# A graph attention layer on one core: VectorE converts all chunks of the first two adjacency tiles, takes three of four rows in every even normalise group, and makes the prologue's row statistics in halves

### What does this kernel compute?

```python
h  = jnp.maximum(_layernorm(x, axis=-1), 0.0)
wh = jnp.matmul(h, weight).reshape(n, H, OUT_PER_HEAD)
logit_parent = jnp.einsum('nhf,hf->nh', wh, a_src)
logit_child  = jnp.einsum('nhf,hf->nh', wh, a_dst)
e   = leaky_relu(logit_parent[:, None, :] + logit_child[None, :, :], 0.2)
att = softmax(where(adj[..., None] > 0, e, -9e15), axis=1)
out = x + einsum('njh,jhf->nhf', att, wh).reshape(n, -1)
```

### Which lines change?

VectorE converts all four chunks of tiles 0 and 1, and all of them inside the prologue; ScalarE begins with tile 2. In even groups VectorE normalises three of the four rows and ScalarE one; odd groups stay at two and two. Each piece's row statistics are made in two halves, unrolled, with the normalising of the piece before around them. SyncE asks for tile 2 in two halves, behind the table's first and second piece, and for tile 3 behind the third piece instead of behind the mean row. ScalarE's loop over group pairs is unrolled, and its square root for the next piece moves into a pair. Two waits ahead of the kernel's last reductions are dropped.

```diff
@@ -53,7 +53,8 @@
     SET = TILES // PIECES
     GROUP = 4
     GROUPS = TILES // GROUP
-    BY_VECTOR = 2
+    BY_VECTOR = (3, 2)
+    EARLY = 2
     BANK = 512
 
     CHUNK = 2048
@@ -344,16 +345,25 @@
 
             return LISTS * i + r - lag, (r - lag) % LISTS, i + (r - lag) // LISTS
 
-        def chunks_of(t, q, taken):
-
-            return t * len(taken) + taken.index(q) + 1
+        def is_early(t):
+            return isinstance(t, int) and t < EARLY
+
+        def by_vector(t, q):
+
+            if is_early(t):
+                return t * CHUNKS + q + 1
+            return EARLY * CHUNKS + (t - EARLY) * len(VECTOR_CHUNKS) + VECTOR_CHUNKS.index(q) + 1
+
+        def by_scalar(t, q):
+
+            return (t - EARLY) * len(SCALAR_CHUNKS) + SCALAR_CHUNKS.index(q) + 1
 
         def wait_edges(eng, t, q):
 
-            if q in VECTOR_CHUNKS:
-                wait(eng, edges_by_vector, chunks_of(t, q, VECTOR_CHUNKS))
+            if is_early(t) or q in VECTOR_CHUNKS:
+                wait(eng, edges_by_vector, by_vector(t, q))
             else:
-                wait(eng, edges_by_scalar, chunks_of(t, q, SCALAR_CHUNKS))
+                wait(eng, edges_by_scalar, by_scalar(t, q))
 
         def is_tile(t):
             return not isinstance(t, int) or 0 <= t < TILES
@@ -387,30 +397,32 @@
                              x_rows[:, k * TURNS:(k + 1) * TURNS, :, :].rearrange("p c a d -> p c (a d)")) \
                     .then_inc(x_landed[k], 16)
 
-            def load_tile(turn, a):
+            def load_tile(turn, a, chunks=range(CHUNKS)):
                 t, b = turn * TURN + a, a % 2
-                for q in range(CHUNKS):
+                for q in chunks:
                     s = b * CHUNKS + q
 
-                    if q in VECTOR_CHUNKS:
-                        wait(sp, edges_by_vector, chunks_of(t - 2, q, VECTOR_CHUNKS))
+                    if is_early(t - 2) or q in VECTOR_CHUNKS:
+                        wait(sp, edges_by_vector, by_vector(t - 2, q))
                     else:
-                        wait(sp, signs_taken, chunks_of(t - 2, q, SCALAR_CHUNKS))
+                        wait(sp, signs_taken, by_scalar(t - 2, q))
                     sp.dma_start(adj_ring[:, s:s + 1, :], adj_rows[:, one(turn), a, q * CHUNK:(q + 1) * CHUNK]) \
                         .then_inc(adj_landed[s], 16)
 
             load_tile(0, 0)
             load_tile(0, 1)
             for k in range(PIECES):
-                if k == 1:
-                    load_tile(0, 2)
+                if k in (1, 2):
+                    load_tile(0, 2, range(2 * k - 2, 2 * k))
+                if k == 3:
+                    load_tile(0, 3)
                 sp.wait_ge(group_staged, SET // GROUP * (k + 1))
                 sp.dma_start(table_rows[:, k * TURNS:(k + 1) * TURNS, :, :].rearrange("p c a r -> p c (a r)"),
                              near_all[:, k * SET:(k + 1) * SET, :].rearrange("p (c a) r -> p c (a r)", a=TURN)) \
                     .then_inc(table_sent, 16)
             sp.wait_ge(mean_staged, 1)
             sp.dma_start(table[MEAN_ROW:MEAN_ROW + 1, :], mean_stage[:]).then_inc(mean_sent, 16)
-            for a in range(3, TURN):
+            for a in range(4, TURN):
                 load_tile(0, a)
             with sp.Fori(1, BITS) as turn:
                 for a in range(TURN):
@@ -530,7 +542,7 @@
             def normalise(g, u):
 
                 wait(act, group_turned, g - 1)
-                for a in range(BY_VECTOR, GROUP):
+                for a in range(BY_VECTOR[u], GROUP):
                     t = GROUP * g + a
                     done = nc.scalar.activation(normed[u][:, a, :], x_all[:, one(t), :].squeeze(1), ACT.Identity,
                                                 bias=shift[:, one(t)], scale=rstd[:, one(t)])
@@ -546,7 +558,7 @@
 
             def keep_positive(t, b, q):
 
-                act.wait_ge(signs_taken, chunks_of(t, q, SCALAR_CHUNKS))
+                act.wait_ge(signs_taken, by_scalar(t, q))
                 nc.scalar.activation(edge[b][:, q * CHUNK:(q + 1) * CHUNK], edge[b][:, q * CHUNK:(q + 1) * CHUNK],
                                      ACT.Relu).then_inc(edges_by_scalar, 1)
 
@@ -563,41 +575,27 @@
                 nc.scalar.activation(parent[:, bass.ds(GROUP * g, GROUP), :].rearrange("p (k a) h -> p k a h", k=2),
                                      projected(u)[:, :, :, ROW:AUG], ACT.Copy).then_inc(group_staged, 1)
 
-            def group_pair(i, last=False):
-                relu_group(2 * i + 1, 1)
-                normalise(2 * i + 3, 1)
-                stage_group(2 * i, 0)
-                relu_group(2 * i + 2, 0)
-                if not last:
-                    normalise(2 * i + 4, 0)
-                stage_group(2 * i + 1, 1)
-
             deviation(0)
             act.wait_ge(shift_made, 1)
             normalise(0, 0)
             normalise(1, 1)
             relu_group(0, 0)
             normalise(2, 0)
-            for k in range(1, PIECES):
-                deviation(k)
-                act.wait_ge(shift_made, k + 1)
-                if k == 2:
-                    for q in SCALAR_CHUNKS:
-                        take_sign(0, 0, 0, q)
-                for i in range(2 * k - 2, 2 * k) if k == 1 else ():
-                    group_pair(i)
-                if k > 1:
-                    with act.Fori(2 * k - 2, 2 * k) as i:
-                        group_pair(i)
-            group_pair(GROUPS // 2 - 2, last=True)
+            for i in range(GROUPS // 2 - 1):
+                k, starts = divmod(2 * i + 4, SET // GROUP)
+                relu_group(2 * i + 1, 1)
+                normalise(2 * i + 3, 1)
+                stage_group(2 * i, 0)
+                relu_group(2 * i + 2, 0)
+                if starts == 0 and k < PIECES:
+                    deviation(k)
+                    act.wait_ge(shift_made, k + 1)
+                if k < PIECES:
+                    normalise(2 * i + 4, 0)
+                stage_group(2 * i + 1, 1)
             relu_group(GROUPS - 1, 1)
             for u in range(2):
                 stage_group(GROUPS - 2 + u, u)
-            for q in SCALAR_CHUNKS:
-                keep_positive(0, 0, q)
-            for q in SCALAR_CHUNKS:
-                take_sign(1, 1, 0, q)
-                keep_positive(1, 1, q)
 
             def keep_begin(t, b):
                 act.wait_ge(begin_summed, t + 1)
@@ -699,12 +697,10 @@
                                     ALU.add).then_inc(w_aug_made, 1)
 
 
-            def row_stats(k):
+            def row_stats(k, half):
                 dve.wait_ge(x_landed[k], 16)
-                with dve.Fori(k * SET // 8, (k + 1) * SET // 8) as i:
-                    for r in range(8):
-                        nc.vector.bn_stats(stats[:, one(8 * i + r), :].squeeze(1),
-                                           x_all[:, one(8 * i + r), :].squeeze(1)).then_inc(stats_made, 1)
+                for t in range(k * SET + half * SET // 2, k * SET + (half + 1) * SET // 2):
+                    nc.vector.bn_stats(stats[:, t, :], x_all[:, t, :]).then_inc(stats_made, 1)
 
             def row_variances(k):
                 of = slice(k * SET, (k + 1) * SET)
@@ -733,7 +729,7 @@
             def normalise(g, u):
 
                 wait(dve, group_turned, g - 1)
-                for a in range(BY_VECTOR):
+                for a in range(BY_VECTOR[u]):
                     t = GROUP * g + a
                     done = nc.vector.tensor_scalar(normed[u][:, a, :], x_all[:, one(t), :].squeeze(1),
                                                    mean[:, one(t)], rstd[:, one(t)], ALU.subtract, ALU.mult)
@@ -744,28 +740,36 @@
                 for q in chunks:
                     s = b * CHUNKS + q
                     dve.wait_ge(adj_landed[s], 16 * before + 16)
-                    if q == VECTOR_CHUNKS[0]:
+                    if q == VECTOR_CHUNKS[0] and not is_early(t):
                         wait(dve, words_packed, t - 1)
                     nc.vector.tensor_scalar(edge[b][:, q * CHUNK:(q + 1) * CHUNK], adj_ring[:, s, :], 0.0, None,
                                             ALU.is_gt).then_inc(edges_by_vector, 1)
 
+            def normalise_pair(i):
+                for u in range(2):
+                    normalise(2 * i + u, u)
+
             for k in range(PIECES + 1):
-                if k < PIECES:
-                    row_stats(k)
-                    row_variances(k)
-                if k == 1:
-                    dve.wait_ge(shift_made, k)
-                    normalise(0, 0)
-                    normalise(1, 1)
                 if k > 0:
                     dve.wait_ge(shift_made, k)
-                    with dve.Fori(max(1, (k - 1) * SET // GROUP // 2), k * SET // GROUP // 2) as i:
-                        for u in range(2):
-                            normalise(2 * i + u, u)
+                    normalise_pair(2 * k - 2)
+                if k > 2:
+                    convert(k - 3, k - 3, 0, (2,) if k == 3 else (1,))
```

(18 more changed lines are left out.)

### Where does the old version spend its time?

The page is one execution under the profiler, slowest core; times in us unless marked ns, Lnnn a source line. Parts: engine busy times, 40 slices in busy tenths (PEclk is TensorE's granted clock), DMA queues, the critical chain, the costliest instruction groups (busy, mean ns, idle before and its releaser), DMA issues.

```text
span 775.4 us, 12750 instructions
## 1 busy us (share of the span) xinstructions
PE 563.2 (73%) x2710; PEld 367.9 (47%) x2757; DVE 670.4 (86%) x2670; ACT 561.6 (72%) x679; POOL 453.2 (58%) x397
## 2 busy tenths in 40 slices
PE   0586578777787778777777777877778777877775
PEld 0572235444454444455445444545445444445544
DVE  8835899989989988998999998999899898899875
ACT  1799987777777876777776876778777787677610
POOL 3002576666665766667666576667665776666661
PEclk9989788878887887887887887887888788788876
DMA  8987999999999999999999999999999999999820
GB/s 327 412 305 292 417 411 411 413 416 415 414 413 415 416 416 413 414 415 416 415 414 414 419 412 416 415 414 416 415 414 414 415 415 416 414 415 415 331 56 20
DMA packets 53315, 299.09 MB, mean 386 GB/s; under 512 B 11071, under 2 KB 12735, under 8 KB 20530
## 3 DMA queue, kind: packets, MB, share of 16 engines
q1 hardware_dynamic: 41010, 281.36, 88.6%
q0 software_dynamic: 12288, 17.55, 6.4%
HBM read 298.78 MB, written 8.52 MB: 396 GB/s over the span
## 4 chain that ended last, share of the span: by engine, by line
PE 33%; DMA 31%; DVE 13%; ACT 11%; issue 9%; POOL 1%; DVEq 1%; ACTq 0%; SPq 0%; POOLq 0%
DMA adj_ring<-in_adj_dram 31%; PE words L1211 13%; PE summed L1248 8%; ACT edge L544 5%; PE words L1200 4%; DVE edge L749 3%; ACT edge L550 3%; DVE work L933 3%; PE small L1233 2%; PE summed L1245 2%; PE summed L1249 2%; DVE work L867 1%; DVE share_more L921 1%; PE words L1173 1%; DVE work L937 1%
## 5 line engine op out<-in xcount | busy, mean ns | idle before, releaser
L496 POOL DMA_INDIRECT near_all<-table,index x320 | 369.8, 1156 | 161.2 <-issue 161.2
L1211 PE MATMUL words<-edge,eye_bits 128*128 128x512 bf16 x978 | 265.5, 410 | 10.4 <-ACT edge L550 5.7
L544 ACT ACTIVATE edge<-adj_ring 128x2048 bf16<-128x2048 f32 x128 | 243.7, 1905 | 6.6 <-DMA adj_ring<-in_adj_dram 5.4
L550 ACT ACTIVATE edge<-edge 128x2048 bf16<-128x2048 bf16 x128 | 244.4, 1910 | 4.0
L1211 PEld LDWEIGHTS words<-edge,eye_bits 128*128 128x128 bf16 x1024 | 102.7, 114 | 147.7 <-issue 64.9
L749 DVE TENSOR_SCALAR edge<-adj_ring 128x2048 bf16<-128x2048 f32 x128 | 158.0, 1235 | 8.6 <-DMA adj_ring<-in_adj_dram 8.6
L502 POOL DMA_INDIRECT near_all<-table,index x64 | 76.5, 1196 | 143.9 <-issue 109.2
L1233 PE MATMUL small<-child_more,work 128*128 128x44 f32 x128 | 29.9, 327 | 152.1 <-DVE work L867 152.1
L1248 PE MATMUL summed<-work,eye 128*128 128x128 f32 x640 | 127.9, 373 | 1.2 <-DVE work L937 1.2
L1248 PEld LDWEIGHTS summed<-work,eye 128*128 128x128 f32 x640 | 118.3, 279 | 1.4 <-DVE work L937 1.4
L1233 PEld LDWEIGHTS small<-child_more,work 128*128 128x128 f32 x128 | 23.3, 228 | 156.5 <-DVE child_more L861 156.5
(11 more groups left out here) (103 smaller groups left out, 765.8 us busy)
## 6 DMA issues: line engine op xcount, KB each, us to landing
adj_ring<-in_adj_dram SPq DMA_DIRECT2D x256, 1024.0 KB, 18.7
near_all<-table,index POOLq DMA_INDIRECT x384, 5.6
table<-near_all SPq DMA_DIRECT2D x4, 1056.0 KB, 5.2
x_all<-in_x_dram SPq DMA_DIRECT2D x4, 1024.0 KB, 10.2
out_dram<-x_all SPq DMA_DIRECT2D x3, 1024.0 KB, 17.9
out_dram<-x_all SPq DMA_DIRECT2D x1, 512.0 KB, 23.3
out_dram<-x_all SPq DMA_DIRECT2D x1, 256.0 KB, 2.0
out_dram<-x_all SPq DMA_DIRECT2D x4, 64.0 KB, 1.6
```

Of the source, the lines that this page charges most:

```text
L496: pool.indirect_dma_start(near[k][:, s, :], None, table, bass.IndirectOffsetOnAxis(ap=index[k][:, s:s + 1].bitcast(U32), axis=0), bounds_c ...
L544: nc.scalar.activation(edge[b][:, q * CHUNK:(q + 1) * CHUNK], adj_ring[:, b * CHUNKS + q, :], ACT.Sign) \
L550: nc.scalar.activation(edge[b][:, q * CHUNK:(q + 1) * CHUNK], edge[b][:, q * CHUNK:(q + 1) * CHUNK], ACT.Relu).then_inc(edges_by_scalar, 1)
L1211: done = nc.tensor.matmul(words[b][:, h * BANK:(h + 1) * BANK], eye_bits[:, c, :], edge[b][:, at:at + BANK], start=False, stop=(c == BITS ...
```

### What were the times without the change?

| what | value |
|---|---|
| time, median of 3 runs | 778.25 us (777.6 to 778.36) |
| the profiled execution: time, span | 777.24 us, 775.4 us |
| busy share of the span | VectorE 86%, TensorE 73%, ScalarE 72%, GpSimd 58% |
| share of 16 DMA engines, plain queue / gather queue | 88.6% / 6.4% |
| moved | 299.09 MB, mean 386 GB/s |

### What was predicted before the run?

Transfers were taken to bound the main loop; filling the prologue's idle transfer time was worth at most 11.1 us, data and arithmetic coming some 10 us earlier, counted as 9 for bubbles: 769.0 us, range 765.5 to 774.0 us.

### Did it help?

New time over old: 0.9843, so faster.

The changed kernel takes 766.48 us (median of 6, 764.95 to 767.29) beside 778.04 us (777.52 to 779.79) for the kernel before: ratio 0.9843, 95% interval 0.9831 to 0.9855, or 11.6 us less. The profiled execution took 764.95 us with a span of 763.1 us, 12.3 us less than before's span.

What follows compares the result with a forecast made beforehand.

Steps and rivals of the forecast that it cites:

- the gap: Prologue, 40 to 70 us: DMA engines move 262 GB/s against the main loop's 415; missing transfer worth at most 11.1 us.
- bubbles: Prologue: some idle transfer time remains as VectorE converts between statistics and normalising, so 9 us counted, not some 10.
- ScalarE's first pass over tile 2: End of prologue: expected to start near 57 us instead of 67.1 us, as ScalarE has less prologue work.
- The transfers set the pace of the main loop: Main loop: DMA engines are busy throughout at 415 GB/s, so time won earlier is kept to the end.
- the ring of two tiles: Prologue: both tile buffers full, awaiting conversions; SyncE's queue waits 26.4 us for VectorE's and 24.2 us for ScalarE's.
- The prologue gets about 7 us shorter: Prologue: ScalarE loses 18.6 us of conversions and normalising in all, about 7 us of it shortening the prologue.
- VectorE has room: Prologue, 40 to 70 us: VectorE, busy for 12.5 us and idle for 17.5, can take 9 or 10 us more work.

### Why was the prediction right?

I had forecast 769.0 us (765.5 to 774.0); 766.48 us were measured, 11.6 us less than before where I had counted on 9. The direction was right, and so was what bounds the time; the gap was priced slightly too small, too much was taken off for bubbles, and one reason was wrong.

The main cause: the DMA engines no longer stand idle in the prologue. From 40 to 70 us they moved 262 GB/s before and 424 GB/s after; the main loop runs at 415 GB/s in both and follows the transfers, so the time won there stays to the end. The span fell by 12.3 us, and 5.0 MB more had been moved after 100 us, which at 415 GB/s are 12.0 us. When tile 3 alone was asked for late, with all arithmetic of the change in place and ScalarE's first pass over tile 2 even 1.2 us earlier, the DMA engines fell to 48 GB/s for 7 us and the kernel took 772.18 us, 5.7 us more (4.8 us when each is set beside the kernel before of its own series).

- **The transfers set the pace of the main loop**: right, by the run just told. In their best 10 us of the prologue (20 to 30 us, in both kernels) they moved 428 GB/s. The Trainium skill, in "DMA: Bandwidth & Descriptors", section Bandwidth, gives a ceiling of 435 GB/s for the fabric of one core; the trace agrees with it in that no stretch read here lies above it.
- **The gap from 40 to 70 us is worth 11.1 us, the most that the change can win there**: slightly too small. The gap began before 40 us (392 GB/s from 30 to 40 us, 424 after), and I priced the missing part at the main loop's 415 GB/s while the prologue reaches 424. With both, 30 x (424 - 262)/415 + 10 x (424 - 392)/415 = 12.5 us, beside 12.3 us of span.
- **Some bubbles remain, so 9 us**: this is the term that was mis-sized. I had taken off some 2 us. None remained: 423, 422 and 428 GB/s in 40 to 55, 55 to 62 and 62 to 70 us.
- **The gap stands because the ring of two tiles is full**: right for tile 3, which may be asked for only when tile 1 is out of the ring. Before, ScalarE's first pass over tile 1 ended at 65.27 us (63.36 + 1.91) and SyncE asked for tile 3 at 65.29 us. With the change, tile 1's first chunk was free at 41.2 us (39.98 + 1.22), and the request came at 46.66 us, right behind the third table piece at 46.22 us: now the order of the queue holds it, and with the engines at 423 GB/s in that stretch it costs nothing.
- **The prologue gets about 7 us shorter, because ScalarE loses that work**: the size was right (the copy of the mean row, the prologue's last step on VectorE, stood at 59.5 us before and 52.5 us after), the reason was wrong, so that the size came out is luck. ScalarE's first pass over tile 2, put near 57 us and found at 57.4, rests on the same reason. With the conversions moved to VectorE but the statistics in one go ahead of the normalising, the mean row came at 58.5 us, almost as late as before. With the statistics in halves and the conversions left as before, ScalarE's two passes over tile 0 included, it came at 51.4 us. And with the third row given back to ScalarE in the changed kernel, it came at 51.3 us and the kernel took 765.71 us, no longer than with it. What shortened the prologue is that a piece's first groups are normalised before the next piece's statistics: TensorE's first turn moved from 20.9 to 15.2 us, and stood at 19.2 us where the statistics were left in one go. I had not priced the statistics' place at all; it is worth 6.8 us, the difference between the kernel with conversions and requests alone (772.54 us) and the same kernel with the statistics in halves between other work (765.71 us).
- **VectorE has room, 17.5 us idle from 40 to 70 us for 9 or 10 us of new work**: right for that stretch, where it was busy for 12.5 us before and 18.7 us after. That is 6.2 us more, since half of the eight conversions of tiles 0 and 1 lie before 40 us. But in the changed kernel it is busy for 9.83 of the 10 us from 30 to 40, and the chain that ended last (the work followed back from the last instruction) runs over it almost without a break from 9 to 42 us. It sets the prologue's pace there now, and that fits the run in which taking a row from ScalarE won nothing.

The two halves of the change close different parts of the gap. Conversions and requests alone took 6.4 us off (778.98 to 772.54): they fill most of 55 to 70 us (365 and 389 GB/s in its two parts), since tile 1 leaves the ring before the prologue ends. Statistics and normalising alone took 7.5 us off (to 771.43): they pull the whole prologue forward and fill most of 40 to 55 us (367 GB/s, 283 before).

These lines of the chain that ended last, in the changed kernel (start, duration, work), show VectorE's turn at it:

```profile
31.04 1.37 DVE work L734 x5
32.41 1.14 DVE edge L745
33.55 1.56 DVE stats L703 x8
35.11 1.27 DVE work L734 x5
36.38 1.14 DVE edge L745
37.51 1.56 DVE stats L703 x8
```

Conversions (edge), normalising (work) and statistics follow each other with hardly a pause.

### What carries over to other kernels?

Where a main loop is held by its transfers, look in the prologue for stretches in which they run below the loop's rate: the missing megabytes, divided by that rate, are what can be won, and they are won by whatever frees the buffers or moves the requests forward. Judge such a change by the megabytes moved at a fixed time, not by waits of the queue or by how early the loop's arithmetic begins. Before work is moved off a busy engine, ask which engine the others wait for: here the order of one engine's own work was worth as much as the work taken off the other.

### What did the runs show that was not expected?

- Unrolled row statistics cost VectorE less: eight take 1.64 us in a row, where in the loop with register addresses they took 1.90 us with another 0.23 us ahead of the next eight. A piece's sixteen took 4.1, 4.1, 4.0 and 3.7 us before and 3.2 or 3.3 us after, over four pieces some 3 us less. It is in both half-changes and was not tried by itself.
- The table's pieces land later, 11.8 us after their request in the median in place of 5.2 us. The order of the requests does not explain it alone: with conversions and requests as in the change and the statistics in one go it is 5.7 us, with the order of before and only the normalising side changed 10.2 us. The first gather stands at 68.1 us, 5.4 us after its index is made (71.6 us before, 1.1 us after it). With tile 3 asked for late it came at 62.7 us, again 1.1 us after its index, and the kernel took longer all the same; what the wait costs by itself was not tried.
